# Eight-core transformer block: the last key tile of two head groups by products with a 0/1 matrix

## The diff under test

The last key tile (tile 7) of groups 0 and 1 is no longer copied to `k_stk` by DMA. A 0/1 matrix `spread` [128, 3, 4, 96] in bf16 is filled by GpSimd, with one memset and twelve affine selects, after its second `rstd_of` and before its first `products_qk`. For each part and head one TensorE product of `spread` with the part puts the rows of a head on their 96 partitions in PSUM, and ScalarE casts the result into `k_stk`. The second-half pieces of these two groups (4 of each) are cut by key tile: two of them have two heads by 256 keys, one has 4 heads by tile 6, one has 4 heads by tile 7, each with the mask added by a product and with a plain reduction for the maxima. Group 0's shift rows are turned by 8 small products directly to partitions 96 and 97 in PSUM and copied by VectorE and ScalarE, half each, into `q_stk`, without DMA. The plan is put in another order: 17 pieces and group 0's shift are early and 2 more pieces precede the first `X`, where 16 early events and 9 more preceded it. Some DMAs are moved between the queues of SyncE and GpSimd. Some semaphores of VectorE are merged (left out below, with the lists of names).

```diff
@@ -57,7 +57,7 @@
 ONES = float(np.uint32(0x3F803F80).view(np.float32))
 OW = 32
 VW = HD + 1
-NSTK, FIRST = 5, 4
+NSTK, FIRST, TURNED = 5, 4, 2
 HALF = SEQ // 2
 
 
@@ -80,6 +80,12 @@
     return kb // (T // 2) * P + (P if kb in OWN else min(P, ((others_before(kb) + 1) * P + 1) // (SHARE - 1) + 1))
 
 
+def keys_of(n):
+
+    n -= SECOND
+    return (range(2 * n, 2 * n + 2), 0, 2 * P) if n < 2 else (range(HG), n * P, (n + 1) * P)
+
+
 def after(eng, sem, n):
 
     if n > 0:
@@ -113,13 +119,14 @@
 
 
 def attention_plan():
-    ahead = [("S", u, n) for u in range(3) for n in range(HG)] + [("S", 0, n) for n in range(HG, SECOND)]
+    ahead = [("S", u, n) for u in range(2) for n in range(HG)] + [("S", 0, n) for n in range(HG, len(PIECES))]
+    ahead += [("S", 2, 0), ("SHIFT", 0)]
 
 
     queue = [("S", u, n) for u in range(GROUPS) for n in range(len(PIECES)) if ("S", u, n) not in ahead]
-    for u in range(GROUPS):
+    for u in range(1, GROUPS):
         at = queue.index(("S", u, len(PIECES) - 1)) + 1
-        queue.insert(min(at + (2 if u else 1), len(queue)), ("SHIFT", u))
+        queue.insert(min(at + 2, len(queue)), ("SHIFT", u))
     start, queue = queue[:START], queue[START:]
     plan, given, rate = ahead + start, 0, len(queue) / ((GROUPS - 1) * T - T // 2)
     project = [("PROJ", i, n) for i in range(NQT) for n in range(1 + 3 * DONE_C)]
@@ -150,7 +157,7 @@
 
 PROJECT_AT = ((GROUPS - 2) * T + 5, (GROUPS - 2) * T + 9)
 DONE_C = CH - 1
-EARLY, START = 4 * HG, 9
+EARLY, START = 2 * HG + len(PIECES) - HG + 2, 2
 PLAN = attention_plan()
 S_EVENTS = [e for e in PLAN if e[0] in ("S", "SHIFT", "OUT", "TURN")]
 S_AT = {e: n for n, e in enumerate(S_EVENTS)}
@@ -165,7 +172,7 @@
 
 
 WO_AT = GROUPS - FIRST + 1
-EARLY_AT = (0, 6, EARLY - 6)
+EARLY_AT = (0, 2 * HG, EARLY - 1 - 2 * HG)
 
 def build(nc, x_d, wq0_d, w0r_d, biases_d, wff_d, lb0_d, wq_d, wk_d, wv_d, wo_d, w1m_d, lb1_d,
           cos_d, sin_d, mask_d, out_d):
...
@@ -343,7 +351,7 @@
             eng.dma_start(q_stk[slot][KR:KR + 2, :, :].rearrange("r h s -> r (h s)"), shift_t[slot][:, :]).then_inc(shift_in[slot], 16)
 
         def shift_landed(eng, u):
-            eng.wait_ge(shift_in[u % NSTK], (u // NSTK + 1) * 16)
+            eng.wait_ge(shift_in[u % NSTK], (u // NSTK + (u % NSTK > 0)) * 16)
 
         def last_keys(eng, n, done):
 
@@ -405,9 +413,15 @@
                 load_keys(sp, u, 0, SEQ, first_in[u % NSTK])
 
             for n in range(len(JOBS)):
-                if n == len(JOBS) - 1:
-                    last_keys(sp, n, k7_in)
+                if n == JOBS.index((5, "k")):
+                    written(sp, JOBS.index((4, "k")))
+                    load_keys(sp, 0, HALF, 5 * P, second_in[0])
+                elif n == len(JOBS) - 1:
+                    written(sp, n - 2, n - 1)
+                    load_keys(sp, 1, HALF, 7 * P, second_in[1])
                 write_parts(n)
+                if n == JOBS.index((5, "k")):
+                    last_keys(sp, n, k5_in)
                 if n == JOBS.index((T // 2 - 1, "k")):
                     written(sp, n - 1, n)
                     sp.wait_ge(S["wq_r"], 1)
@@ -417,15 +431,14 @@
                             sp.wait_ge(S["p2_full"], T)
                         load_queries(sp, u, 0, P, first_in[u])
                         load_keys(sp, u, 0, HALF, first_in[u])
-            written(sp, *range(len(JOBS) - 3, len(JOBS)))
-            load_keys(sp, 1, HALF, SEQ, second_in[1])
+            written(sp, len(JOBS) - 1)
+            load_keys(sp, 2, HALF, SEQ, second_in[2])
             for e in PLAN:
-                if e[0] == "SHIFT":
+                if e[0] == "SHIFT" and e[1]:
                     shift_rows(sp, e[1])
-                    if e[1] == 0:
-                        for u in range(2, FIRST):
-                            load_keys(sp, u, HALF, SEQ, second_in[u])
-                    elif e[1] + FIRST - 1 < GROUPS:
+                    if e[1] == 1:
+                        load_keys(sp, 3, HALF, SEQ, second_in[3])
+                    if e[1] + FIRST - 1 < GROUPS:
                         load_whole(e[1] + FIRST - 1)
                     elif e[1] == WO_AT:
                         sp.wait_ge(S["v_full"], T)
@@ -505,6 +518,16 @@
             g.memset(vpad[:, :, HEADS * VW:], 0.0).then_inc(S["ones_r"], 1)
             g.memset(vpad[:, :, 0:HEADS * VW].rearrange("p t (h w) -> p t h w", w=VW)[:, :, :, HD:], 1.0).then_inc(S["ones_r"], 1)
             rstd_of(1, 1)
+            g.memset(spread[:, :, :, :, :], 0.0).then_inc(S["memz"], 1)
+            pool.wait_ge(S["memz"], 4)
+
+            for k, blocks in enumerate(((2, 4, 5), (1, 3), (0,))):
+                for b in blocks:
+                    for half in range(2):
+                        rows = spread[half * GF:(half + 1) * GF, k, :, b, :]
+                        g.affine_select(out=rows, in_=rows, compare_op=ALU.not_equal, fill=1.0, base=0,
+                                        pattern=[[-1, HG], [-HG, HD]], channel_multiplier=1).then_inc(S["spread_r"], 1)
+            pool.wait_ge(S["spread_r"], 2 * NT)
             for t in range(T):
                 products_qk(t, 0)
 
@@ -533,15 +556,14 @@
             rstd_of(T - 1, 2)
             q4, k5, k6 = range(len(JOBS) - 4, len(JOBS) - 1)
             written(pool, q4)
-            for u in range(2):
-                load_queries(g, u, P, QS, tile1_in[u])
+            load_queries(g, 0, P, QS, tile1_in[0])
             last_keys(g, k6, k6_in)
-            written(pool, k5)
-            load_keys(g, 0, HALF, JOBS[k6][0] * P, second_in[0])
-            for n in range(1, NSTK):
-                ones_row(n)
+            load_queries(g, 1, P, QS, tile1_in[1])
+            ones_row(1)
             for u in range(2, FIRST):
                 load_queries(g, u, P, QS, tile1_in[u])
+            for n in range(2, NSTK):
+                ones_row(n)
 
             for e in PLAN:
                 if e[0] != "X":
@@ -653,6 +675,23 @@
             def sub_job(n, k):
                 pe.wait_ge(S[("hi_r", "mid_r")[k]], n + 1)
                 take_off(bank_of(n), negb, part[buffer_of(n)][:, :, place(n, k), :], ("hi_sub", "mid_sub")[k])
+
+            def spread_bank(u):
+                return (b_k, b_own)[u]
+
+            def spread_keys(u, k):
+
+                n = len(JOBS) - 1
+                rows = slice(u % 2 * GF, (u % 2 + 1) * GF)
+                pe.wait_ge(S[("hi_r", "mid_r", "low_r")[k]], n + 1)
+                if k == 0:
+                    pe.wait_ge(S["spread_r"], 2 * NT)
+                for h in range(HG):
+                    last = te.matmul(spread_bank(u)[0:KR, h * P:(h + 1) * P], spread[rows, k, h].rearrange("p b d -> p (b d)"),
+                                     part[buffer_of(n)][rows, 0, place(n, k), :], start=(k == 0 and h == 0),
+                                     stop=(k == NPARTS - 1 and h == HG - 1), skip_group_check=True)
+                if k == NPARTS - 1:
+                    last.then_inc(S["stk_full"], 1)
 
             def step(t):
                 r = t - 2
...
@@ -740,15 +779,35 @@
                 elif u < FIRST and n == SECOND:
                     pe.wait_ge(second_in[u], 16 * NPARTS)
                     if u == 0:
-                        pe.wait_ge(k6_in, 16 * NT)
-                        pe.wait_ge(k7_in, 16 * NT)
+                        pe.wait_ge(k5_in, 16 * NT)
+                elif u == 0 and n == SECOND + 2:
+                    pe.wait_ge(k6_in, 16 * NT)
+                elif u < TURNED and n == SECOND + 3:
+                    pe.wait_ge(S["stk_r"], u + 1)
                 bank = s_free(("S", u, n))
+                if u < TURNED and n >= SECOND:
+                    heads, k0, k1 = keys_of(n)
+                    for j, h in enumerate(heads):
+                        te.matmul(bank[:, j * (k1 - k0):(j + 1) * (k1 - k0)], q_stk[u][0:KR, h, P:QS],
+                                  k_stk[u][0:KR, h, HALF + k0:HALF + k1], start=(j == 0), stop=False, skip_group_check=True)
+                    te.matmul(bank.rearrange("p (j k) -> p j k", j=len(heads)), identb[:, :],
+                              stair[:, k0:k1].unsqueeze(1).broadcast_to([P, len(heads), k1 - k0]), start=False, stop=True,
+                              skip_group_check=True).then_inc(S["s_full"], 1)
+                    return
                 te.matmul(bank, q_stk[u % NSTK][0:KR, h, qt * P:(qt + 1) * P],
                           k_stk[u % NSTK][0:KR, h, kh * HALF:(kh + 1) * HALF], start=True, stop=True).then_inc(S["s_full"], 1)
 
             def shifts(u):
                 pe.wait_ge(S["nl_r"], u + 1)
                 bank = s_free(("SHIFT", u))
+                if u == 0:
+                    pe.wait_ge(S["low_r"], len(JOBS))
+                    for j in range(HG * NQT):
+                        half, at = divmod(j, HG)
+                        last = te.matmul((bank, ps[:, S_RING, :])[half].bitcast(BF16)[KR:KR + 2, at * P:(at + 1) * P], nshift[:, :, j // NQT, j % NQT],
```

(96 more changed lines are left out.)

## The computation

```python
x = x + attn0(layernorm(x)) + ffn0(layernorm(x))
xn = layernorm(x)
q, k, v = (proj(w) for w in (wq, wk, wv))          # B, 32 heads, T=1024, 16
q, k = _apply_rope(q, sin, cos), _apply_rope(k, sin, cos)
scores = jnp.einsum('bnth,bnsh->bnts', q, k) * (1.0 / math.sqrt(h))
scores = jnp.where(causal, scores, -jnp.inf)
attn = jax.nn.softmax(scores, axis=-1)
x = x + jnp.einsum('btc,dc->btd', merge(attn @ v), wo) + ffn1(xn)
```

## Baseline

| | before |
|---|---|
| time, median of 3 runs | 264.92 us (264.59 to 265.99) |
| the profiled execution, its own time | 262.86 us |
| its span on the slowest core | 261.1 us |
| PE busy | 226.0 us (87%) |
| DVE busy | 200.1 us (77%) |
| ACT busy | 128.8 us (49%) |
| POOL busy | 123.5 us (47%) |
| PE's share of the chain that ended last | 57% |
| DVE's, DMA's and POOL's shares of it | 19%, 5%, 5% |

### One profiled run, no edit

One profiled execution on the slowest core, in us unless ns is written; L12 is line 12 of the kernel. 1 busy time (PEld: TensorE's weight loads), 2 busy tenths in 40 slices (PEclk: granted clock), 3 DMA queues, 4 the chain that ended last, 5 costly groups with the idle time before them and its releaser, 6 DMA issues.

```text
span 261.1 us, 4775 instructions; the slowest of 8 cores (257.8 to 261.1 us)
## 1 busy us (share of the span) xinstructions
PE 226.0 (87%) x1633; PEld 152.3 (58%) x1633; DVE 200.1 (77%) x492; ACT 128.8 (49%) x240; POOL 123.5 (47%) x125
## 2 busy tenths in 40 slices
PE   4588688699989999999889994679999999999974
PEld 1365455577757878778566751146566566566542
DVE  1585699899999998968989786847898899983101
ACT  2484873743745455360535623034764665876220
POOL 3009691796487879989240589700100101045000
PEclk9999999999999999999999999559999999999997
DMA  6988019600112202023048465662666255000002
GB/s 158 265 203 299 1 27 273 172 16 0 34 29 62 60 0 63 0 58 61 29 89 179 95 126 67 135 136 45 147 119 140 56 115 159 8 0 3 0 3 80
DMA packets 31112, 22.91 MB, mean 88 GB/s; under 512 B 22158, under 2 KB 25518, under 8 KB 30704
## 3 DMA queue, kind: packets, MB, share of 16 engines
q1 hardware_dynamic: 30400, 21.92, 35.1%
q0 software_dynamic: 688, 0.69, 2.1%
HBM read 17.91 MB, written 4.46 MB: 86 GB/s over the span
## 4 chain that ended last, share of the span: by engine, by line
PE 57%; DVE 19%; issue 6%; DMA 5%; POOL 5%; ACT 3%; SPq 3%; DVEq 0%; POOLq 0%; ACTq 0%
PE ps L576 22%; PE ps L794 7%; PE ps L746 7%; PE ps L774 6%; PE ps L582 3%; DMA raw<-in_w0r 3%; POOL prod_qk L490 3%; DVE ps L1198 2%; PE ps L588 2%; PE ps L834 2%; DVE masked L1415 2%; DVE ps L1180 2%; SPq L353 1%; DMA q_stk<-shift_t 1%; PE ps L684 1%
## 5 line engine op out<-in xcount | busy, mean ns | idle before, releaser
L1102 ACT ACTIVATE probs<-ps 128x1024 f32<-128x1024 f32 (+3 forms) x64 | 43.8, 707 | 44.2 <-PE ps L774 29.6
L1415 DVE CUSTOM_DVE_ANT_0 masked<-ps,stair 128x512 bf16<-128x512 f32 x64 | 41.6, 687 | 9.6 <-PE ps L746 9.1
L554 POOL TENSOR_SCALAR_AFFINE_SELECT probs<-probs 128x512 f32<-128x512 f32 x16 | 10.1, 634 | 63.8 <-ACT probs L1102 63.8
L490 POOL TENSOR_TENSOR prod_qk<-qkv 128x1024 f32<-128x1024 f32 x16 | 37.9, 2376 | 4.3 <-DVE ps L1198 3.2
L501 POOL TENSOR_TENSOR prod_av<-pe,qkv 128x1024 f32<-128x1024 f32 x15 | 35.7, 2393 | 6.8 <-ACT pe L986 6.8
L746 PE MATMUL ps<-k_stk,q_stk 96*128 96x512 bf16 x96 | 34.9, 416 | 4.3 <-DMA k_stk<-part 3.4
L774 PE MATMUL ps<-q_stk,k_stk 98*128 98x256 bf16 (+5 forms) x256 | 31.7, 239 | 2.7 <-DMA q_stk<-shift_t 2.7
L774 PEld LDWEIGHTS ps<-q_stk,k_stk 98*128 98x128 bf16 x256 | 20.6, 100 | 15.1 <-DMA q_stk<-shift_t 3.5
L461 POOL TENSOR_TENSOR rstd<-vare,neg_half 128x1 f32<-128x1 f32 x16 | 8.8, 550 | 41.6 <-DVE vare L1144 38.4
L794 PE MATMUL ps<-probs,vpad 128*32 128x256 f32 (+5 forms) x512 | 23.9, 305 | 0.0
L961 ACT CAST part<-ps 128x512 bf16<-128x512 f32 x30 | 17.5, 584 | 12.2 <-PE ps L588 6.0
(11 more groups left out here) (178 smaller groups left out, 515.3 us busy)
## 6 DMA issues: line engine op xcount, KB each, us to landing
kparts<-part SPq DMA_DIRECT2D x16, 192.0 KB, 3.4
xs<-in_x SPq DMA_DIRECT2D x8, 256.0 KB, 6.3
k_stk<-kparts SPq DMA_DIRECT2D x4, 384.0 KB, 5.1
k_stk<-kparts SPq DMA_DIRECT2D x11, 128.0 KB, 4.3
k_stk<-kparts SPq DMA_DIRECT2D x7, 192.0 KB, 4.3
raws<-in_wq SPq DMA_DIRECT2D x4, 256.0 KB, 4.9
raws<-in_wff SPq DMA_DIRECT2D x4, 256.0 KB, 7.9
raws<-in_wk SPq DMA_DIRECT2D x1, 1024.0 KB, 8.6
```

Source lines behind the costliest of these rows:

```text
L490: g.tensor_tensor(prod_qk[:, d:d + h], q[:, d:d + h].unsqueeze(2).broadcast_to([P, h, HD, HKV]), k.unsqueeze(1).broadcast_to([P, h, HD, HK ...
L1102: sc.activation(probs[:, n % P_RING, :, q0:QS], src, ACT.Exp, scale=SM_SCALE).then_inc(S["x_read"], 1)
L1415: v.tensor_tensor_reduce(masked[:, k % 2, :], src, stair[:, :], 1.0, -3.0e38, ALU.add, ALU.max, col).then_inc(S["s_read"], 1)
```

## Forecast, written ahead of the run

Two stretches were taken to decide: the wait for data around 160 us, with TensorE's cooled clock after it, and GpSimd's filling at the start. -7.2 + 4.3 = -2.9 us gave 262.0 us, in 8 of 10 cases 257.5 to 265.8.

## Timing with the edit

New time over old: 1.005, so close to no change.

The changed kernel takes 266.34 us against 265.08 us before (medians of 21 runs each). Over the undisturbed runs the ratio is 1.005 with a 95% interval of 1.0035 to 1.0065: 1.3 us slower. (In some executions the cores of one die run at a lower clock, at 275 us and more; they are left out of all ratios here.) 262.0 us was forecast.

The account below looks back on a forecast made before the run.

Parts of the forecast that it names:

- 7.2 us of gain around the first score product: Around 160 us: first score product 6.1 us sooner, clock giving back 2.5, five later pieces costing 1.4; net 7.2 us gained.
- The two transfers replaced by products: Near 160 us, products and casts replace key-tile copies and shift-row transfer; first score product near 165.3 us, 6.1 us less.
- a key chain later by 0.6 us: Before the first score product: last key tile's chain some 0.6 us later, as two more maxima precede its rotation.
- The clock gives back 2.5 us: From 171.5 us: without the long wait TensorE's clock stays high, regaining half of some 5 us at the lower level.
- Five pieces behind the first score product, 1.4 us: Five more score pieces fall behind that product, where TensorE is busy 42.34 of 43.50 us; cost about 1.4 us.
- The filling, 4.3 us: At the start, GpSimd's 0/1 matrix ahead of its first product: 4.0 us with issue, plus 0.3 for TensorE idling longer.
- The way to the other side: Idle start drops the clock there, denser maxima halve the gain: -3.6 + 4.3 + 1.5, about 267 us; slower had 0.13.
- the denser plan: Around the first score product: the denser plan of maxima gives back half of the gain, leaving -3.6 us.

## Review

### Why the prediction was wrong

**The outcome and its main cause.** The kernel became 0.5% slower (1.0035 to 1.0065) because the 0/1 matrix is filled on the path that sets the end. GpSimd fills it in 5.02 us directly ahead of its first product of the first block's attention, VectorE waits for that product, and what follows waits for VectorE in turn. With that filling alone added to the old kernel the time rose by 1.78%, 4.7 us; with the filling moved into an earlier wait of GpSimd the changed kernel was 1.1% faster than the old one (0.9868 to 0.9914). So the rest of the change is worth 2.9 us, and the filling costs more than that.

The prediction had this cost, and had the way it acts. It failed in what it set against it: 7.2 us of gain around the first score product (the first product of the second pass, with its shift), where 2.9 us came.

- **The two transfers replaced by products: right, 0.5 us less than forecast.** Forecast was that the first score product comes 6.1 us sooner, after a key chain later by 0.6 us, so 6.7 us less between the last key tile's casts and that product. Measured in the mean of the eight cores: 12.25 us became 6.02, 6.2 us less.
- **The clock gives back 2.5 us: this step failed.** The prediction took it that without the long wait TensorE stays at its upper level, 2.4 GHz. In two of the eight cores of the changed kernel it did; in the six others it fell to 1.2 GHz at the first score products, after a wait of 1.8 us. From the first of them to the first weighting of the values the mean is 5.13 us, against 5.22 before, so the clock gave back 0.1 us and not 2.5. That stretch takes 3.64 us in the two cores that kept the clock and 6.5 to 6.7 us in two of those that did not, more than in any core before (4.7 to 5.7 us). Before, TensorE was at its lower level for about 14 us (10 us in one core), but most of that lay ahead of this stretch, around waits; in the changed kernel it was there for 3.4 us in four cores and 6.8 us in two, most of it within the stretch. The size was too large as well: with seven products that nobody reads put into that wait (and the filling moved) all eight cores kept the clock, and the stretch was 3.64 us in each, 1.6 us less than before. The kernel then took 259.1 us at a ratio of 0.9848, against 0.9891 without them; the intervals of the two ratios overlap, so the size in time is less sure than the mechanism. The Trainium skill, "TensorE: Matmul & The Clock Gate", section "Part 1: The HAM clock gate", says of the rise of the clock under sustained products that its moment varies from run to run. The traces here show such a spread in the fall, between the cores of one execution: with the filling moved, the same wait, 1.77 and 1.78 us, is followed by a granted clock of 0.63 in one core and of 1.00 in another.
- **Five pieces behind the first score product, 1.4 us: right in mechanism, too small.** A piece there costs about TensorE's time and not VectorE's maximum of 0.61 us: three plain pieces more behind that product in the old kernel cost 0.98 us, of which 0.4 to 0.5 us is a wait that the prediction's case does not have, so 0.16 to 0.33 us each where 0.28 had been taken. But the change also cuts group 1's four last pieces by key tile, and each then has a mask product of 0.22 us of its own; this was not in the sum. From the first weighting to the end the mean rose by 2.26 us; with five of the pieces, three of them cut ones, put back ahead of that product (and the filling moved) it was 2.4 us shorter, and the time the same within the interval.
- **The filling, 4.3 us: right in mechanism, somewhat too small.** The filling itself was priced at 4.0 us, from a single select's 0.22 us, and takes 5.02 us: twelve selects in a row take 0.31 us each from start to start. Of its effect, 4.3 us in the sum, the run with the filling alone shows 4.7 us.
- **Not foreseen: long DMA issues of SyncE.** In four cores of the changed kernel the three issues that load group 1's first keys take 3.1 to 4.3 us and not 1.9, all later issues move with them, and ScalarE waits for a buffer to be written out (3.67 us on core 2, where it had been 1.34 us on the old kernel's slowest core). From GpSimd's first product to the last cast that makes 139.6 to 141.8 us in these cores, against 138.2 to 138.5 us in the others. A packet of instructions goes through the DMA engines at that moment in every core; it takes 1.6 to 2.9 us in these four, the longest where the issues are longest, and 0.4 to 0.6 us in the others. In the old kernel it came ahead of these issues and took 0.3 to 0.5 us. That the packet causes the length of the issues is argued from this, not shown by a run. The Trainium skill, "Runtime: NRT & Kernel Launch", section "Instruction fetch mechanics", says that an engine's instructions are fetched in blocks through a DMA queue of their own, and that this is mostly hidden. If the packet is such a fetch, it was hidden in four of these eight cores and, as far as this argument goes, not in the other four.

The way to the other side that the prediction named, about 267 us, was half right. It had the clock fall in the idle time at the start, and it does fall there: TensorE waits 5.0 to 6.3 us behind the filling, and from 30 to 35 us the granted clock is 0.50 to 0.70 in all eight cores, where before it was 1.00 in seven of them. But that cost little: in the four cores without the long issues the stretch from GpSimd's first product to the last cast is 0.2 to 0.6 us longer than the mean before. The clock that mattered was that at the score products, and a full maximum of VectorE per piece was not what the denser plan cost. So it is in part by luck that 267 us is nearer to the 266.34 measured than the 262.0 forecast.

By stretches, in the means of the eight cores of one profiled execution each: up to GpSimd's first product +5.4 us; from there to the last cast +1.3; to the first score product -6.2; to the first weighting of the values -0.1; to the end +2.3. That is +2.6 us, where the medians of the times show +1.3; the profiled execution of the old kernel was 2.2 us faster than its median. The forecast, cut in the same way, was +4.3, +0.6, -6.7, and for the last two together -2.5 and +1.4.

### What to carry to other kernels

A constant is not free because it is made once. What counts is where its instructions stand in the order of an engine: the same 13 instructions cost 4.7 us directly ahead of a product that others wait for, and at most 0.2 us when they stood 13 us sooner, in a wait (GpSimd's first product then starts at 20.55 us in the mean, against 20.34 without them).

A gain that rests on TensorE's clock staying up must be looked for in every core. With the wait cut to 1.8 us the clock stayed up in two of eight cores and not in six. Seven products that nobody reads, put into that wait, kept it up in all eight, and the slowest core sets the time. A second fall, at the last products, still parts the cores by up to 0.9 us: from the turning of the last output to the end four of them take 8.0 to 8.5 us and four 7.6 to 7.7 us.

When the order of a queue is packed tightly, compare the same landmarks over all cores, not only the slowest one: here it separated a shift common to all (the filling) from two that hit some cores (the clock and the long issues).

### What the runs showed of the hardware

- The clock fell after 1.77 us without a product in one core, and in another it did not after 1.78 us. TensorE had been doing the same in both: it was busy 5.76 and 5.77 us of the 8 us that end with the wait.
- In the changed kernel the clock was low for 3.4 us in four of the six cores in which it fell, and for 6.8 us in the other two, though the same instructions followed.
- A fall of the clock at the last products lengthened the stretch from the turning of the last output to the end from 7.5 or 7.6 us (three cores of the changed kernel) to 8.3 to 8.7 us (the other five, at a mean clock of 0.68 to 0.78 up to TensorE's last product).
- Twelve affine selects of 64x64 took 3.73 us in a row at 21 us, and 4.35 us when the same kernel made them at 8 us.
- Three DMA issues of SyncE took 3.1 to 4.3 us where an instruction packet at that moment took 1.6 to 2.9 us, and 1.8 to 1.9 us where it took 0.4 to 0.6 us; in the core with the longest packet 3.02 us of the 4.31 were one issue, where one takes 0.6 us elsewhere.
